# Paged attention: cached values loaded page by page by SyncE instead of gathered by GpSimd

### Which function is being tuned?

```python
x, pages, lens, cond = _rec_inputs()       # x (32, 32, 512), pages (32, 16), lens and cond (32,)

def attention(x, Wq, Wk, Wv, Wo, q_norm_w, k_norm_w, k_cache, v_cache, block_table, cache_seqlens):
    q, k, v = project(x, Wq), project(x, Wk), project(x, Wv)      # heads of 128
    q, k = rope(rmsnorm(q, q_norm_w), pos), rope(rmsnorm(k, k_norm_w), pos)
    kc = k_cache[block_table].reshape(bsz, 512, HK, D)            # 64 pages of 32 tokens
    vc = v_cache[block_table].reshape(bsz, 512, HK, D)
    k_all, v_all = concatenate([kc, k]), concatenate([vc, v])     # 544 keys
    scores = where(valid, einsum('bqhd,bkhd->bhqk', q, k_all) * SCALE, -1e30)
    probs = softmax(scores)
    return einsum('bqhd', probs, v_all).reshape(bsz, 32, 4096) @ Wo.T

x = x + attention(x, ...)
x = x + einsum('bct,bcd->bdt', x, weights[cond])
```

### Which lines change?

The row-number table and GpSimd's gathers are removed, with the copies that feed them. SyncE loads each of a sequence's 16 value pages (32 rows of 4 KB) with a transfer of its own: those of sequence 0 during the projections, beside the early key pages; those of sequence 1 ahead of the loop of the attention; and those of each later sequence in the loop, behind its key pages and behind the wait for the values' buffer.

```diff
-def gather_values(nc, sh, v_c, par, chunks):
-    for c in chunks:
-        nc.gpsimd.indirect_dma_start(sh.v_raw[:, par, c, :], None, v_c, bass.IndirectOffsetOnAxis(sh.row_now[:, par, c:c + 1], 0),
-                                     bounds_check=PAGES * PSIZE - 1).then_inc(sh.v_in[par], 16)
-def place_rows(nc, sh, b, par):
-    nc.gpsimd.tensor_copy(sh.row_now[:, par, :], sh.v_row[:, bass.ds(b * VCH, VCH)]).then_inc(sh.row_set, 1)
+def load_values(nc, sh, v_c, par, page, places):
+    by_page = v_c.rearrange("(g s) c -> g s c", s=PSIZE)
+    for n in places:
+        c, quarter = n // BT, n % BT
+        nc.sync.dma_start(sh.v_raw[quarter * PSIZE:(quarter + 1) * PSIZE, par, c, :],
+                          by_page[bass.ds(page[n], 1)].rearrange("o s c -> (o s) c")).then_inc(sh.v_in[par], 16)
...
                     sp.dma_start(sh.k_raw[:, b, i, :], kT[bass.ds(early_page[i], 1)].rearrange("o d c -> d (o c)")).then_inc(sh.k_in[b], 16)
+                if b == 0:
+                    load_values(nc, sh, v_c, 0, early_page, (n, n + 1))
...
-            pool.wait_ge(sh.rows_done, 1)
-            place_rows(nc, sh, 0, 0)
-            pool.wait_ge(sh.row_set, 1)
-            pool.wait_ge(tab, 2)
-            gather_values(nc, sh, v_c, 0, range(VCH))
...
-            dve.wait_ge(sh.attn_in, ATTN_IN)
-            nc.vector.tensor_scalar(page_f[:, :], sh.page_i[:, :], float(PSIZE), sh.slot_of_p[:, :], ALU.mult, ALU.add).then_inc(page_cast, 1)
-            dve.wait_ge(page_cast, 1)
-            nc.vector.tensor_copy(sh.v_row[:, :], page_f[:, :]).then_inc(sh.rows_done, 1)
...
                 sp.wait_ge(sh.kqv_sent[o], 16 * CHUNKS * TILES // 4)
+            load_values(nc, sh, v_c, 1, page_numbers(nc, sh.table, 1), range(NPP))
             with sp.Fori(1, UNITS // TRIP) as trip:
...
                     load_pages(par, page)
                     wait(sp, quad_done, quads)
+                    load_values(nc, sh, v_c, par, page, range(NPP))
                     load_fresh_v(nc, sh, v_f, par, b)
                     store(par, trip * 2 + (par - 2), quads)
...
-                        wait(pe, v_in[par], trips(w) * (16 * VCH))
+                        wait(pe, v_in[par], trips(w) * (16 * NPP))
...
-                x = u.back(GATHER_LAG)
-                if x.within(UNITS - HK) and x.j % HK in (0,) + GATHER_AT:
-                    h, par = x.j % HK, (x.j // HK + 1) % 2
-                    b = batch(x) + 1
-                    if h == 0:
-                        wait(pool, quad_done, x.quad())
-                        place_rows(nc, sh, b, par)
-                    else:
-                        waits(pool, pool_passed, [(sh.row_set, b + 1), (quad_done, x.quad(-(h // QUAD)))])
-                        gather_values(nc, sh, v_c, par, (GATHER_AT.index(h),))
```

More of the change, by code:

```diff
@@ L39 @@
 LO_AT = (2, 4, 5, 6)
-GATHER_LAG = 6
-GATHER_AT = (1, 3, 5, 6)
-ATTN_IN = 16 * (3 + BT)
+ATTN_IN = 16 * 3
 FRESH_IN = 16 * QUAD
@@ L129, in __init__ @@
         self.table = sb("table", [1, B * NPP], I32)
-        self.page_i = sb("page_i", [P, B * VCH], I32)
         self.slot_of_p = sb("slot_of_p", [P, 1])
-        self.v_row = sb("v_row", [P, B * VCH], I32)
-        self.row_now = sb("row_now", [P, 2, VCH], I32)
         self.seq_i = sb("seq_i", [P, B], I32)
@@ L142, in __init__ @@
         self.wo_raw = sb("wo_raw", [P, 2, R, HID])
-        self.attn_in, self.rows_done, self.row_set = sem("attn_in"), sem("rows_done"), sem("row_set")
+        self.attn_in = sem("attn_in")
         self.vf_zero = sem("vf_zero")
@@ L188, in heads4, with project @@
     return ap.rearrange("p (h d) -> p h d", d=D)
-def project(nc, sh, xT, w_all, seq_tile, seq, inv_freq, sidx, q_w, k_w, pages, page_of_chunk, kT, v_c, iota, ident_d, kq_f, v_f):
+def project(nc, sh, xT, w_all, seq_tile, seq, inv_freq, sidx, q_w, k_w, pages, kT, v_c, iota, ident_d, kq_f, v_f):
     s = Scope(nc)
@@ L227, in project @@
         outb = part(spare, 12 * NC_, 4 * NC_, [4], "sn")
-        page_f = sb("page_f", [P, B * VCH])
         ss = sb("ss", [P, 2, 4])
@@ L237, in project @@
         x_in, w0_in = [sem(f"x_in{k}") for k in range(KC)], [sem(f"w0_in{k}") for k in range(KC)]
-        small_in, ident_in, page_cast = sem("small_in"), sem("ident_in"), sem("page_cast")
+        small_in, ident_in = sem("small_in"), sem("ident_in")
         w_in = [sem("w_in0"), sem("w_in1")]
@@ L293, in _ @@
             sp.dma_start(w_raw[:, 1, :, :], w_all[1]).then_inc(w_in[1], 16)
-            for g in range(BT):
-                sp.dma_start(sh.page_i[g * PSIZE:(g + 1) * PSIZE, :], page_of_chunk[g].partition_broadcast(PSIZE)).then_inc(sh.attn_in, 16)
             sp.dma_start(sh.table[:, :], pages).then_inc(sh.attn_in, 16)
@@ L1001, in _, with program @@
                 nc.tensor.matmul(Y[t][:, :], blocks[:, t, :], x_sb[:, t, :], start=True, stop=True).then_inc(mix_done, 1)
-def program(nc, xT, x_tok, w_all, woT, seq, seq_tile, pages, page_of_chunk, cond, q_w, k_w, kT, v_c, mix, inv_freq, sidx, iota, eye, out):
+def program(nc, xT, x_tok, w_all, woT, seq, seq_tile, pages, cond, q_w, k_w, kT, v_c, mix, inv_freq, sidx, iota, eye, out):
     kq_f = nc.dram_tensor("kq_fresh", [B, D, HK * S + HK * P], F32).ap()
@@ L1010, in program @@
     with sh.ctx:
-        project(nc, sh, xT, w_all, seq_tile, seq, inv_freq, sidx, q_w, k_w, pages, page_of_chunk, kT, v_c, iota, eye, kq_f, v_f.rearrange("b s c -> (b s) c"))
+        project(nc, sh, xT, w_all, seq_tile, seq, inv_freq, sidx, q_w, k_w, pages, kT, v_c, iota, eye, kq_f, v_f.rearrange("b s c -> (b s) c"))
         late = Late(nc)
@@ L1035 @@
         "pages": cont(a["itok_Bx16_0_63"].reshape(1, B * NPP)),
-        "page_of_chunk": cont(a["itok_Bx16_0_63"].reshape(B * VCH, BT).T),
         "cond": cont(a["itok_B_0_15"].reshape(1, B)),
```

### What did one profiled run look like?

One profiled execution on the slowest core, in us unless ns is written; L12 is line 12 of the kernel. 1 busy time (PEld: TensorE's weight loads), 2 busy tenths in 40 slices (PEclk: granted clock), 3 DMA queues, 4 the chain that ended last, 5 costly groups with the idle time before them and its releaser, 6 DMA issues. The chain is left out here.

```text
span 1213.6 us, 27530 instructions
## 1 busy us (share of the span) xinstructions
PE 1118.9 (92%) x7440; PEld 997.3 (82%) x7440; DVE 1031.6 (85%) x2274; ACT 572.6 (47%) x1241; POOL 661.3 (54%) x727
## 2 busy tenths in 40 slices
PE   7988999999779989999899999999999899999998
PEld 5866888888679888888888888888888888888885
DVE  6399988888799999999999999999999997455455
ACT  4344555555445655565655555555556565000000
POOL 0277988889846656565566665566565562000000
PEclk9999999999989999999999999999999999999999
DMA  6655343332556867868777786777868671555331
GB/s 233 218 159 155 114 145 124 117 117 84 165 184 228 269 233 259 270 227 269 224 262 258 234 279 229 258 241 251 277 215 274 225 239 62 165 156 156 111 97 69
DMA packets 197561, 238.19 MB, mean 196 GB/s; under 512 B 18323, under 2 KB 162195, under 8 KB 196116
## 3 DMA queue, kind: packets, MB, share of 16 engines
q1 hardware_dynamic: 177554, 170.51, 44.0%
q0 software_dynamic: 18432, 67.12, 15.9%
q10 hardware_dynamic: 1538, 0.13, 0.1%
HBM read 197.84 MB, written 39.85 MB: 196 GB/s over the span
## 5 line engine op out<-in xcount | busy, mean ns | idle before, releaser
L739 ACT ACTIVATE prob<-score,nbias,q_scale 128x544 f32<-128x544 f32 x256 | 215.4, 842 | 289.4 <-DVE nbias L873 289.4
L710 PE MATMUL outT<-pT,v_raw 128*128 128x128 f32 x2048 | 270.6, 275 | 0.3 <-DMA v_raw<-in_v_c,row_now 0.3
L710 PEld LDWEIGHTS outT<-pT,v_raw 128*128 128x128 f32 x2048 | 248.7, 192 | 0.8 <-DMA v_raw<-in_v_c,row_now 0.8
L845 DVE TENSOR_TENSOR k_lo<-k_raw,k_hi 128x544 fp32r<-128x544 f32 x256 | 236.6, 924 | 1.0
L768 POOL TENSOR_SCALAR k_hi<-k_raw 128x544 fp32r<-128x544 f32 x256 | 223.0, 881 | 15.5 <-PE scores L686 9.4
L693 PE MATMUL probsT<-ident,prob 128*128 128x128 f32 x1024 | 158.7, 278 | 59.7 <-ACT pT L729 59.3
L860 DVE CUSTOM_DVE_ANT_0 score<-scores,mask 128x544 f32<-128x544 f32 x256 | 182.8, 714 | 8.1 <-DVE mask L855 6.7
L693 PEld LDWEIGHTS probsT<-ident,prob 128*128 128x128 f32 x1024 | 112.1, 141 | 86.0 <-issue 52.0
L684 PE MATMUL scores<-k_hi,q_hi 128*128 128x272 f32 x512 | 170.2, 332 | 9.5 <-DVE q_lo L832 4.7
L165 POOL DMA_INDIRECT v_raw<-in_v_c,row_now x128 | 154.2, 1205 | 37.7 <-issue 25.7
L461 POOL TENSOR_TENSOR o_raw<-o_raw,v_raw 128x256 f32<-128x256 f32 x160 | 142.5, 911 | 28.2 <-ACT o_raw L419 27.6
(11 more groups left out here) (106 smaller groups left out, 1987.6 us busy)
## 6 DMA issues: line engine op xcount, KB each, us to landing
k_raw<-in_kT SPq DMA_DIRECT2D x512, 128.0 KB
kq_fresh<-o_raw SPq DMA_DIRECT2D x80, 256.0 KB, 2.3
q_raw<-kq_fresh SPq DMA_DIRECT2D x32, 512.0 KB
heads_out<-o_out SPq DMA_DIRECT2D x32, 384.0 KB
o_raw<-heads_out SPq DMA_DIRECT2D x6, 2048.0 KB, 9.4
wo_raw<-in_w_all SPq DMA_DIRECT2D x11, 1024.0 KB, 5.6
wo_raw<-in_woT SPq DMA_DIRECT2D x8, 1024.0 KB, 11.6
v_fresh_all<-o_raw SPq DMA_DIRECT2D x16, 256.0 KB, 2.5
```

Source lines behind the costliest of these rows:

```text
L710: mm = nc.tensor.matmul(out, v_raw[:, par, c, hd], pT[:, w.slot(2), c * P:(c + 1) * P], start=(head(w) == 0 and c == 0), stop=False, skip_ ...
L739: nc.scalar.activation(prob[:, quad2(u), head(u), :], score[:, u.slot(2), :], ACT.Exp, bias=nbias[:, u.slot(NS):u.slot(NS) + 1], scale=q_s ...
L845: nc.vector.tensor_tensor(k_lo[:, p4, :].rearrange("p (n c) -> p n c", c=PSIZE), k_raw[:, par, :, h * PSIZE:(h + 1) * PSIZE], k_hi[:, p4, ...
```

### How fast was the old version?

| what | value |
|---|---|
| median of 3 runs | 1217.2 us (1216.67 to 1217.29) |
| profiled execution | 1215.53 us, span 1213.6 us, mean granted clock 0.991 |
| PE busy | 1118.9 us (92%) |
| DVE busy | 1031.6 us (85%) |
| POOL busy | 661.3 us (54%) |
| ACT busy | 572.6 us (47%) |
| DMA queues | hardware 170.51 MB, software (GpSimd's) 67.12 MB |

### Did it help?

The kernel now needs 3.1% more time.

The changed kernel takes 1256.25 us (median of 4 runs, 1250.97 to 1257.59) against 1217.24 us: slower, by a ratio of 1.0313 (95% interval 1.0282 to 1.0343), or 39 us. The forecast was slower, by 81 us, with a range from 1262 to 1318.

What follows compares the result with a forecast made beforehand. SyncE's issuing was taken to become the bound: 3.1 us excess for each of 30 sequences, 93 us, less about 10 us of lead, some 83 us on top of 1217.24; forecast 1298 us, range 1262 to 1318.

Steps and rivals of the forecast that it cites:

- what sets the pace: Attention loop: VectorE sets the pace before; with 16 value pages SyncE's 24.6 us of work passes the engines' 21.5.
- the cycle's terms: SyncE's attention cycle: 15.9 us of existing work plus sixteen value pages at 0.54 each, 8.7, makes 24.6 us.
- 93 less 10: Attention: 3.1 us excess for each of 30 sequences, 93 us, less about 10 us of loads' lead; some 83 left.
- lead: Start of the attention: key pages are issued about 10 us before the next sequence's split, which absorbs part of the excess.
- The other side: Attention loop: value pages issue in under 0.35 us, fit SyncE's 5.6 us wait; about 1192 us; faster by over 0.2%: 0.05.
- Its price for relieving GpSimd: Attention: without gathers VectorE's k_lo loses half its excess of 0.92 over 0.72 us, over 256 units; priced at 25 us.

### Why the direction was right and the size wrong

**The main cause: SyncE's stream of issues became the longest work of a sequence.** With 16 value pages added it has 22.6 us of issuing and address work for each sequence; a cycle takes 22.83 us where it took 21.50, and only 7.1 us of waiting are left in the 28 cycles after the first. With the same amount of bytes issued for each sequence as four transfers, from fixed places, the kernel took 1184.8 us; with 32 transfers of half pages it took 1499.8 (one run); the change with 16 took 1256.2. From 16 to 32 the time grew by 244 us, and 30 cycles that each grew by 8.0 us make 240: nearly one for one. With four transfers SyncE waits for the engines again, so 1184.8 us is about what they need without the gathers. By this estimate the change gains about 32 us on GpSimd and VectorE and loses about 71 to SyncE.

**Right: what sets the pace.** The prediction read from SyncE's timeline that 15.9 us of a 21.5 us cycle were work, that 16 more issues would not fit into the remaining 5.6, and that SyncE would pass VectorE. The trace shows it: SyncE's wait for TensorE fell from 169.5 to 11.8 us, and VectorE's busy share of a stretch of 120 us from 96% to 86%.

**Wrong: the sizes of the cycle's terms.** It took 0.54 us for a value page, as one of the same form and size as a key page, and 24.6 us for the cycle. The 16 value pages took 7.29 us instead of 8.7, or 0.46 each. The form is not the same: a key page is 128 rows of 1 KB and a value page 32 rows of 4 KB, and the issue itself is longer, 370 ns against 333 in the median. What is missing in the loop is an address operation (FUSED_REGOPS in the rows below) for each value page: the line that issues them holds one only in the 16 issues ahead of the loop, 335 to 343 us. The likely reason is that a value page has the same byte offset as the key page whose address has just been worked out. Those 16, with the operation, took 8.27 us, so it accounts for at most about 1.0 of the 1.4 us; at most, because the key pages of the first cycle were slow too, 9.16 us:

```profile
L162 SPq MOVE v_raw<-in_v_c x512: 29/29/38, 57.8 to 1039.2; - x171
L162 SPq DMA_DIRECT2D v_raw<-in_v_c x512: 315/370/526, 57.9 to 1039.3; - x171
L162 SPq FUSED_REGOPS  x16: 37/37/47, 335.3 to 343.3; - x16
```

The 16 key pages also went from 8.62 to 8.05 us; the traces do not show why. The rest of the cycle, with the few waits that were left, came out about 0.2 us longer. Together the cycle, 22.83 us, is 1.8 us under the forecast, 7%. But the loss is only what the cycle has over the engines' 21.5: 1.33 us instead of 3.1, less than half, or 40 us over 30 cycles instead of 93. A small error in the larger of two near terms became a large one in their difference. (The prediction's own terms, 93 less 10, give about 1300 us; its stated 1298 is 2 us under that.)

**Smaller: start and lead.** The first cycle of the loop took 29.2 us, 8.4 more than before, since the value pages of the third sequence wait for the first to be done (4.7 us) and block what stands behind; and the loop began 2.9 us later than before, which was forecast as nothing. Of this, 2.1 us were there already ahead of the second sequence's value pages (the first sequence's fresh queries are issued at 320.50 instead of 318.37); it has not been traced to a cause. In the profiled executions the last sequence's loads begin 48.6 us later (1022.44 against 973.81), and the span is 42.2 us longer, so a lead of 6.4 us was used up, of the 10 that the prediction took.

**The other side** needed a value page under 0.35 us for 16 to fit into SyncE's gap; at 0.46 they did not. Its price for relieving GpSimd, 25 us, was near what the kernel with four transfers shows, 32. There k_lo takes 0.830 us on average instead of 0.924, VectorE's scaling of the probabilities 0.481 instead of 0.559, and VectorE is busy 1000.0 us in all instead of 1031.6.

**Not the cause: the queue, the late store, the clock.** With all the values' bytes on the one hardware queue the four-transfer kernel beats the kernel before. A kernel with 16 transfers of an eighth of the bytes takes 1198.9 us, more than the one with four transfers and all of them. The waits of ScalarE for the late store (68.9 us between 400 and 1000 us) are real, but with the store moved ahead of the value pages they vanish and the kernel still took 1239.2 us, with late key pages instead (76.4 us of GpSimd's waits, 32.5 with the store behind them). The granted clock fell from 0.991 in the kernel before to 0.965 in the changed one, where TensorE idles more; in the kernel with the store moved it was 0.989, and 23 us of the loss remained.

The Trainium skill, DMA: Bandwidth & Descriptors, section Issuing engines are not separate DMA queues, says that transfers started by ScalarE, SyncE or GpSimd run on the same 16 DMA engines and that starting them from several engines saves only the issuing sequencer's time, "which is usually small relative to the DMA itself". The traces agree on each transfer, 0.37 us of issuing against a median of 3.6 to landing; but 7.29 us of issues in a cycle that has 5.6 to spare decided the time here.

### What carries over to other kernels?

An engine that only issues transfers has a budget like any other: add up its issues, address work and register loads for one period and compare it with the period of the engines that compute, before transfers move to it. Where the two are close, the loss is a difference of near numbers, so take each term from a form as like the new one as can be found, and give a wide range. Fewer, larger transfers could turn the loss into a gain: with four instead of 16 for each sequence the kernel took 1184.8 us against 1217. Those four read fixed places; no run here has a form that follows the page table with so few issues on SyncE.

### What did the runs show of the hardware that was not expected?

SyncE's time for one issue depends on the transfer's shape even when each row is one contiguous run of 4 KB: 255 ns with 4 rows, 326 with 16, 370 with 32 and, from fixed places, 432 with 128 (medians). So cutting a transfer's size also shortens its issue, and an experiment that thins the bytes does not leave the issuing as it was.

VectorE's k_lo has two lengths in one kernel. GpSimd's k_hi, which reads the same keys, runs beside the longer one; two stretches of the changed kernel's timeline:

```profile
606.57 0.71 DVE L816 TENSOR_TENSOR k_lo<-k_raw,k_hi 128x544 fp32r<-128x544 f32 x1
...
611.86 2.16 POOL L751 TENSOR_SCALAR k_hi<-k_raw 128x544 fp32r<-128x544 f32 x2
612.36 1.15 DVE L816 TENSOR_TENSOR k_lo<-k_raw,k_hi 128x544 fp32r<-128x544 f32 x1
```

The first k_lo has no k_hi beside it and takes 0.71 us; the second, started inside a pair of them, 1.15. Of the 256 k_lo of a kernel, 126 took over 0.9 us before and 70 after the change, all but one of them in each beside a k_hi. A gather alone beside it did not lengthen a k_lo: 62 of them before took 0.71 us on average. So what changed is how often a k_lo ran long beside a k_hi; the gathers did not slow it themselves. The Trainium skill, SBUF — State Buffer, section SBUF: two separate sides, says that VectorE and GpSimd share one pair of ports as an exclusive lock, also against VectorE operations with two inputs in SBUF; the two lengths agree with that in kind, and no run here measured the lock itself.

Where TensorE idled behind the late store, it then worked for a stretch at a lower clock. Windows of the changed kernel: the stretch and its length, busy time of PE, PEld, DVE, ACT and POOL, then the granted clock:

```profile
610.00:613.80 3.80, 0.12 (x2) 0.00 (x0) 3.53 (x8) 1.06 (x3) 2.52 (x3) 1.00 0.40 131
614.20:617.10 2.90, 2.90 (x16) 2.90 (x15) 1.33 (x4) 1.74 (x5) 0.00 (x0) 0.52 0.94 331
618.00:628.00 10.00, 10.00 (x90) 10.00 (x89) 8.88 (x26) 6.64 (x14) 4.35 (x6) 1.00 0.89 273
```

After 3.7 us in which it did nothing, TensorE works at a granted clock of 0.52, near the lower of its two levels (1.2 and 2.4 GHz), and from 618 us at full speed again. Eight products with the value pages take 1.89 us in that stretch and took 1.06 just ahead of the idle time. That costs TensorE time, but here a SyncE that was behind set the pace.
